# Another schedule for the stage between ratio attention and the layers

### Which function is being tuned?

```python
# x: (1, 4096, 256) f32; everything is float32
sa, ca, ga, sb, cb, gb = six vectors of 256 made from L0_c and L0_wmod
h = _layernorm(x) * (1 + ca) + sa
q, k, v = split(h @ w_qkv + b_qkv)            # 16 heads of 16
q, k = elu(q) + 1, elu(k) + 1
attn = (rope(q) @ rope(k).T / (q @ k.T)) @ v
x = x + ga * (attn @ w_out + b_out)           # <- the stage that is changed
h = _layernorm(x) * (1 + cb) + sb             # <- the stage that is changed
x = x + gb * two_layers(h)    # each: windowed attention over 128 tokens, gated MLP
```

### What was edited?

It writes the eight chunks out instead of looping and spreads a chunk over four turns and a lead-in one (loads and pair sums run up to four turns ahead of the normalisation). ps_y and cen get two buffers. ScalarE adds gate x b_out to xT ahead of time; VectorE then adds gate x projection to xT in place, in one operation for each half (no gated, no xs, no copy back). GpSimd adds the two halves of x and of the squares, so the mean and the variance take one matmul each. exp(-0.5 ln) goes to PSUM. ScalarE, not VectorE, does the final scale and shift. w_out is loaded after the first chunk, and a load waits for the two pair sums of the chunk two before it.

```diff
         o01 = sb("o01", [P, DH, CH])
         o23 = sb("o23", [P, DH, CH])
         oT = sb("oT", [P, DH, CH])
-        gated = sb("gated", [P, DH, CH])
+        hsum = sb("hsum2", [P, CH])
+        cen = sb("cen2", [P, 2, DH, CH])
+        sq = sb("sq2", [P, DH, CH])
+        sqsum = sb("sqsum2", [P, CH])
+        lnv = sb("lnv2", [P, CH])
         normed = sb("normed2", [P, DH, CH])
-        xs = sb("xs2", [P, DH, CH])
-        cen = sb("cen2", [P, DH, CH])
-        sq = sb("sq2", [P, DH, CH])
-        lnv = sb("lnv2", [P, CH])
-        rstd = sb("rstd2", [P, CH])
-        ps_y = t.enter_context(nc.psum_tensor("ps_y", [P, DH, CH], F32))
+        bias = sb("bias2", [P, DH])
+        ps_y = t.enter_context(nc.psum_tensor("ps_y", [P, 2, DH, CH], F32))
         ps_s = t.enter_context(nc.psum_tensor("ps_s2", [P, 2, CH], F32))
+        ps_r = t.enter_context(nc.psum_tensor("ps_r2", [P, CH], F32))
         block = t.enter_context(nc.Block())
+        def turns(turn, lowest, highest):
+            for n in range(-highest, NC - lowest):
+                turn(lambda off: n + off if 0 <= n + off < NC else None)
+        def chunk(i):
+            return slice(i * CH, (i + 1) * CH)
 
         @block.sync
         def _(sp):
+            def load(i):
+                if i >= 2:
+                    sp.wait_ge(s["pair_a"], i - 1 + ONE)
+                    sp.wait_ge(s["pair_b"], i - 1 + ONE)
+                for g in range(GROUPS):
+                    sp.dma_start(og[:, i % 2, g], groups_in[g, :, chunk(i)].rearrange("(h p) n -> p h n", p=P))\
+                      .then_inc(s[f"o_loaded{i % 2}"], 16)
+            load(0)
             sp.dma_start(w[:], a["L0_attn_w_out"].rearrange("(h p) n -> p h n", p=P)).then_inc(s["w_loaded"], 16)
-            with sp.Fori(0, NC // 2) as i2:
-                for b in range(2):
-                    i = i2 * 2 + b
-                    sp.wait_ge(s["o_ready"], i2 * 2 + ONE)
-                    for g in range(GROUPS):
-                        sp.dma_start(og[:, b, g], groups_in[g, :, ds(i * CH, CH)].rearrange("(h p) n -> p h n", p=P))\
-                          .then_inc(s[f"o_loaded{b}"], 16)
+            for i in range(1, NC):
+                load(i)
             weights.load_window(sp, 0)
             weights.wait_window(sp)
 
-        def chunks(eng, turn):
-            with eng.Fori(0, NC // 2 - 1) as i2:
-                for b in range(2):
-                    turn(i2 * 2 + b, i2 * 2 + (b + 1), (i2 * 2 + (b + 2), b, i2 + 1))
-            turn(NC - 2, NC - 1, None)
-            turn(NC - 1, None, None)
         @block.gpsimd
         def _(pool):
-            def sum_pair(i, b, i2):
-                pool.wait_ge(s[f"o_loaded{b}"], i2 * (16 * GROUPS) + 16 * GROUPS + ONE)
-                pool.wait_ge(s["o_ready"], i + ONE)
-                nc.gpsimd.tensor_tensor(o23[:], og[:, b, 2], og[:, b, 3], ALU.add).then_inc(s["pair_b"], 1)
-            def turn(i, nxt, ahead):
-                if ahead:
-                    sum_pair(*ahead)
-            nc.gpsimd.memset(f0[:, :, 0:1], 0.0).then_inc(s["zeroed"], 1)
-            nc.gpsimd.memset(f0[:, :, 1 + N:], 0.0).then_inc(s["zeroed"], 1)
-            sum_pair(0, 0, 0)
-            sum_pair(1, 1, 0)
-            chunks(pool, turn)
+            def sum_pair(i):
+                if i is not None:
+                    pool.wait_ge(s[f"o_loaded{i % 2}"], (i // 2 + 1) * 16 * GROUPS + ONE)
+                    if i:
+                        pool.wait_ge(s["o_ready"], i + ONE)
+                    nc.gpsimd.tensor_tensor(o23[:], og[:, i % 2, 2], og[:, i % 2, 3], ALU.add).then_inc(s["pair_b"], 1)
+            def sum_halves(i):
+                if i is not None:
+                    pool.wait_ge(s["x_ready"], i * DH + DH + ONE)
+                    if i:
+                        pool.wait_ge(s["mean_done"], i + ONE)
+                    nc.gpsimd.tensor_tensor(hsum[:], xT[:, 0, chunk(i)], xT[:, 1, chunk(i)], ALU.add).then_inc(s["hsum_ready"], 1)
+            def sum_squares(i):
+                if i is not None:
+                    pool.wait_ge(s["sq_ready"], i + 1 + ONE)
+                    if i:
+                        pool.wait_ge(s["var_done"], i + ONE)
+                    nc.gpsimd.tensor_tensor(sqsum[:], sq[:, 0, :], sq[:, 1, :], ALU.add).then_inc(s["sqsum_ready"], 1)
+            def turn(at):
+                sum_pair(at(3))
+                sum_halves(at(1))
+                sum_squares(at(0))
+            nc.gpsimd.memset(f0[:, :, 0:1], 0.0)
+            nc.gpsimd.memset(f0[:, :, 1 + N:], 0.0)
+            turns(turn, 0, 3)
 
         @block.tensor
         def _(pe):
             def project(i):
-                pe.wait_ge(s["o_ready"], i + 1 + ONE)
-                pe.wait_ge(s["gate_done"], i * DH + ONE)
-                for m in range(DH):
-                    for k in range(DH):
-                        mm = nc.tensor.matmul(ps_y[:, m, :], w[:, k, m * P:(m + 1) * P], oT[:, k, :],
-                                              start=(k == 0), stop=(k == DH - 1))
-                mm.then_inc(s["y_done"], 1)
+                if i is not None:
+                    pe.wait_ge(s["o_ready"], i + 1 + ONE)
+                    if i >= 2:
+                        pe.wait_ge(s["x_ready"], (i - 1) * DH + ONE)
+                    for m in range(DH):
+                        for k in range(DH):
+                            mm = nc.tensor.matmul(ps_y[:, i % 2, m, :], w[:, k, m * P:(m + 1) * P], oT[:, k, :],
+                                                  start=(k == 0), stop=(k == DH - 1))
+                    mm.then_inc(s["y_done"], 1)
 
             def mean(i):
-                pe.wait_ge(s["x_ready"], i + 1 + ONE)
-                pe.wait_ge(s["cen_ready"], i + ONE)
-                for m in range(DH):
-                    mm = nc.tensor.matmul(ps_s[:, 0, :], c.mean_w[:], xs[:, m, :], start=(m == 0), stop=(m == DH - 1))
-                mm.then_inc(s["mean_done"], 1)
-            def turn(i, nxt, ahead):
-                if nxt is not None:
-                    project(nxt)
-                pe.wait_ge(s["sq_ready"], i + 1 + ONE)
-                pe.wait_ge(s["ln_done"], i + ONE)
-                for m in range(DH):
-                    mm = nc.tensor.matmul(ps_s[:, 1, :], c.mean_w[:], sq[:, m, :], start=(m == 0), stop=(m == DH - 1))
-                mm.then_inc(s["var_done"], 1)
-                if nxt is not None:
-                    mean(nxt)
+                if i is not None:
+                    pe.wait_ge(s["hsum_ready"], i + 1 + ONE)
+                    if i:
+                        pe.wait_ge(s["cen_ready"], i + ONE)
+                    nc.tensor.matmul(ps_s[:, 0, :], c.mean_w[:], hsum[:], start=True, stop=True).then_inc(s["mean_done"], 1)
+            def variance(i):
+                if i is not None:
+                    pe.wait_ge(s["sqsum_ready"], i + 1 + ONE)
+                    if i:
+                        pe.wait_ge(s["ln_done"], i + ONE)
+                    nc.tensor.matmul(ps_s[:, 1, :], c.mean_w[:], sqsum[:], start=True, stop=True).then_inc(s["var_done"], 1)
+            def turn(at):
+                project(at(2))
+                mean(at(1))
+                variance(at(0))
 
             pe.wait_ge(s["w_loaded"], 16 + ONE)
-            project(0)
-            mean(0)
-            chunks(pe, turn)
+            turns(turn, 0, 2)
 
         @block.scalar
         def _(act):
+            def add_bias(i):
+                if i is not None:
+                    for m in range(DH):
+                        nc.scalar.activation(xT[:, m, chunk(i)], xT[:, m, chunk(i)], ACT.Identity, bias=bias[:, m:m + 1])\
+                          .then_inc(s["x_biased"], 1)
+            def square(i):
+                if i is not None:
+                    act.wait_ge(s["cen_ready"], i + 1 + ONE)
+                    if i:
+                        act.wait_ge(s["sqsum_ready"], i + ONE)
+                    nc.scalar.activation(sq[:], cen[:, i % 2], ACT.Square).then_inc(s["sq_ready"], 1)
+            def deviation(i):
+                if i is not None:
+                    act.wait_ge(s["var_done"], i + 1 + ONE)
+                    nc.scalar.activation(lnv[:], ps_s[:, 1, :], ACT.Ln, bias=c.eps[:, 0:1]).then_inc(s["ln_done"], 1)
+                    act.wait_ge(s["ln_done"], i + 1 + ONE)
+                    if i:
+                        act.wait_ge(s["norm_done"], i + ONE)
+                    nc.scalar.activation(ps_r[:], lnv[:], ACT.Exp, scale=-0.5).then_inc(s["rstd_ready"], 1)
+            def modulate(i):
+                if i is not None:
+                    act.wait_ge(s["norm_done"], i + 1 + ONE)
+                    for m in range(DH):
+                        nc.scalar.activation(f0[:, m, 1 + i * CH:1 + (i + 1) * CH], normed[:, m, :], ACT.Identity,
+                                             scale=c.mod[:, 4, m:m + 1], bias=c.mod[:, 3, m:m + 1]).then_inc(s["out_ready"], 1)
+            def turn(at):
```

(94 more changed lines are left out.)

### What did one profiled run look like?

How to read it: one execution, slowest core, us unless ns; L and a number is a source line. 1 busy time by engine, 2 the same in 40 slices (tenths; PEclk the granted TensorE clock), 3 DMA queues, 4 the chain that set the end, 5 groups by cost and what they waited for, 6 DMA issues and landing times. The chain is left out here.

```text
span 4509.2 us, 144939 instructions
## 1 busy us (share of the span) xinstructions
PE 4334.0 (96%) x49300; PEld 2050.1 (45%) x49300; DVE 3814.8 (85%) x5704; ACT 3410.0 (76%) x4607; POOL 3225.1 (72%) x2142
## 2 busy tenths in 40 slices
PE   8899999999999999999999999769999998999899
PEld 5344444444444444444444444326666344666443
DVE  6899999999999999999999999758887326888433
ACT  6799999999999999999999999626665233666432
POOL 5899999999999999999999999624443112444210
PEclk9999999999999999999999999989999999999999
DMA  5501101101101101101101001230000001000000
GB/s 164 179 16 29 32 15 29 31 15 30 30 15 31 30 15 31 29 15 31 29 16 31 29 16 30 73 130 6 5 5 5 17 0 28 5 5 5 1 14 23
DMA packets 136799, 139.34 MB, mean 31 GB/s; under 512 B 43352, under 2 KB 103936, under 8 KB 136704
## 3 DMA queue, kind: packets, MB, share of 16 engines
q1 hardware_dynamic: 136704, 138.27, 10.2%
HBM read 92.05 MB, written 46.14 MB: 31 GB/s over the span
## 5 line engine op out<-in xcount | busy, mean ns | idle before, releaser
L763 POOL TENSOR_TENSOR y<-y 128x1024 f32<-128x1024 f32 x1408 | 2619.8, 1895 | 63.9 <-ACT y L858 63.5
L894 DVE TENSOR_TENSOR wt<-ps_n,y 128x512 f32<-128x512 f32 x4096 | 2607.4, 686 | 36.5 <-PE ps_n L781 17.3
L858 ACT ACTIVATE y<-ps_d 128x1024 f32<-128x1024 f32 x2048 | 1991.3, 1032 | 174.5 <-PE ps_d L781 97.6
L781 PE MATMUL ps_n<-qr,kr 96*32 96x512 bf16 x16384 | 1424.7, 380 | 0.0
L781 PE MATMUL ps_d<-qf,kf 96*32 96x512 bf16 x16416 | 1245.2, 379 | 14.4 <-PEq L136 14.4
L801 PE MATMUL ps_o<-wt,v_pair 128*32 128x512 f32 x8200 | 1064.6, 594 | 6.9 <-DVE wt L894 0.5
L781 PEld LDWEIGHTS ps_n<-qr,kr 96*32 96x32 bf16 x16384 | 434.1, 95 | 813.8 <-DVE wt L894 584.6
L781 PEld LDWEIGHTS ps_d<-qf,kf 96*32 96x32 bf16 x16416 | 437.4, 96 | 602.1 <-issue 255.5
L866 ACT ACTIVATE y<-y 128x1024 f32<-128x1024 f32 x640 | 681.7, 1065 | 0.0
L1229 POOL TENSOR_TENSOR wa_pr<-wa_pr,wa_rden 128x1024 f32<-128x1024 f32 x64 | 121.3, 1895 | 504.4 <-DVE wa_rden L1470 504.4
L1256 PE MATMUL wa_ps_p<-w_qkv_l,wa_hst 128*128 128x512 f32 x768 | 355.1, 599 | 16.3 <-POOL wa_hst L1208 14.5
(11 more groups left out here) (156 smaller groups left out, 3846.4 us busy)
## 6 DMA issues: line engine op xcount, KB each, us to landing
qk_parts<-p SPq DMA_DIRECT2D x48, 512.0 KB, 3.9
value_groups<-osb SPq DMA_DIRECT2D x512, 32.0 KB, 1.6
og<-value_groups SPq DMA_DIRECT2D x32, 512.0 KB, 7.6
kf<-qk_parts SPq DMA_DIRECT2D x64, 96.0 KB
kr<-qk_parts SPq DMA_DIRECT2D x64, 96.0 KB
qf<-qk_parts SPq DMA_DIRECT2D x128, 48.0 KB
qr<-qk_parts SPq DMA_DIRECT2D x128, 48.0 KB
xn<-in_L_attn_x SPq DMA_DIRECT2D x8, 512.0 KB, 4.7
```

What stands on the lines that cost most here:

```text
L763: nc.gpsimd.tensor_tensor(y[:, r], y[:, r], y[:, r], ALU.mult).then_inc(sq_pool, 1)
L781: mm = nc.tensor.matmul(out[COLS * g:COLS * (g + 1)], stationary[:, at + COLS * g:at + COLS * (g + 1)], moving, start=True, stop=True)
L858: nc.scalar.activation(y[:, u % YRING], ps_d[:, u % 2], ACT.Abs_reciprocal_sqrt).then_inc(rsqrt_done, 1)
L894: nc.vector.tensor_tensor(wt[:, tile % WRING, :], ps_n[:, tile % NRING, :], y[:, u % YRING, tile % 2, :], ALU.mult).then_inc(w_ready, 1)
```

### How long did it take before?

| what | value |
|---|---|
| median of 3 runs | 4509.37 us |
| the profiled execution's own time | 4511.0 us |
| its span | 4509.2 us |
| TensorE clock granted, mean over the span | 0.984 |
| TensorE busy / VectorE busy, whole span | 4334.0 / 3814.8 us |
| first instruction of the stage | 2895.6 us from the span's start |
| first instruction of the next stage | 3028.07 us |
| projection of chunk 0, of chunk 7 | start at 2910.70, at 3008.90 us |
| loads, 2922 to 2936 us and 2979 to 2994 us | 300 and 337 GB/s |
| stage: TensorE busy from 2910.7 to 3014.3 us | 67.68 of 103.60 us, clock 0.85 |

### What happened to the run time?

Faster: a run takes 1.0% less time than it did.

The changed kernel takes 4465.03 us (median of 4 runs, 4463.15 to 4468.01) where the kernel before takes 4509.57 us (4 runs, 4508.93 to 4512.32): 44.5 us less, a ratio of 0.9899 with a 95% interval of 0.9887 to 0.9911. The profiled execution of after took 4463.15 us. Its span is 4461.4 us.

The account below looks back on a forecast made before the run. The prediction took a chain from oT through the projection back to oT to bound the stage. Seven turns falling from 14.0 to 7.5 us save 46 us, lead-in and tail unchanged: 4509.4 - 46 = 4463 us, between 4453 and 4480.

Parts of the forecast that it names:

- a chain and not a busy engine: Old kernel's stage: oT, projection 6.73 us, gated 1.53, xs, normed, f, pair sum, next oT set a turn of about 14 us.
- The turn: 7.5 us predicted: Changed loop, one chunk: 7.5 us taken, above limits of 5.5 to 6.5 us, the clock deciding how far above.
- 6.5 us for the chain at full clock: Changed loop: projection 3.4 us, residual two operations of 0.75, oT 1.23, handing over some 0.3, together 6.5 us.
- GpSimd's pair, put at 2.7 us: Changed loop, GpSimd: its pair 2.7 us a turn, beside about 2.8 us for two sums of halves.
- Four limits of a turn: Changed loop: chain 6.5 us, VectorE 6.4, GpSimd 2.7 plus about 2.8, loads 6.3; TensorE 5.1 at full clock, 10.2 at half.
- The loads, put at 6.3: Changed loop, loads: 2.1 MB at some 330 GB/s take 6.3 us a turn.
- The tail: From the last projection's end to the next stage: stays near 13.5 us, GpSimd's additions replacing matmuls and ScalarE's modulation VectorE's.
- the lead-in: Stage start to first projection: as before, about 15 us, so no gain counted.
- 46 from the turns alone: The loop's seven turns: each falls from 14.0 to 7.5 us, saving 46 us, the whole forecast gain.
- The way to a slower kernel: Changed loop: program-order waits line up one chunk's chain, about 19 us a turn, giving 4544 us; chance of slower 0.02.

### Why the prediction came close, and which of its terms missed

**What bounded the stage.** The prediction said that a chain and not a busy engine set the turn of the loop (one chunk of 512 tokens): oT (VectorE's sum of the four groups), projection on TensorE, the residual's three operations on VectorE, then normalisation, modulation and the pair sum, and the next oT. The runs bear this out, with one link missing. Moving only VectorE's sum of the groups ahead of the normalisation, in the old kernel, gave 15.0 us (4510.3 to 4495.3). Releasing each chunk's loads by itself as well gave 23.0 us in all: the loads in pairs stood right behind the chain, and the prediction had not looked at their release. Putting VectorE's sum behind the normalisation again in the changed kernel cost 23.7 us (4465.0 to 4488.7).

**The main cause of the 44.5 us** is that chain's shortening from 14.0 to 7.4 us a chunk (7.1 once settled), and it has two halves of like size. One is order: normalisation and modulation no longer stand between a projection and the next oT, and loads no longer come in pairs (23.0 us without removing one operation). The clock is a part of this half: the first seven projections, the same matmuls, took 38.1 us together before and 29.1 with the new order and loads, so up to 9.0 of the 23.0 us came from TensorE's clock; it was not changed by itself. The other half, the remaining 21.5, is less work on VectorE, whose operations with the new order and loads filled a turn of 10.6 us. Of that, the residual in one operation for each half instead of three in all was worth 10.3 us, and the modulation on ScalarE about 5.6 us, each measured by putting it back alone; the 5.6 us that are left were not given to a single edit, and prices taken from the changed kernel need not add up to a gain over the old one. The two GpSimd additions of halves were worth nothing (4463.0 us without them, 4465.0 with). The two buffers of ps_y and cen, the exponential to PSUM and w_out's later load were not tried alone. For the exponential the traces give a hint: with its result in SBUF a normalisation that met GpSimd's pair took 3.08 us, with it in PSUM 1.21.

**The turn: 7.5 us predicted, 7.44 measured as a mean of seven.** The mean is right for partly wrong reasons, and so partly by luck. The prediction had 6.5 us for the chain at full clock and put the rest on the clock. The first two turns are indeed slow by it, 8.79 and 7.83 us with projections of 6.15 and 5.19. The other five are 7.1 us at clock 1.00, so there 0.6 us is not the clock. It is VectorE's oT, 1.98 us instead of 1.23, because it starts while GpSimd adds the squares. With those additions gone oT took 1.22. In the same way GpSimd's pair, put at 2.7 us, took 3.41 because VectorE's pair sum runs beside it; it took 2.35 with no such sum beside it. The Trainium skill's page "SBUF — State Buffer", in "Who interferes with whom", says that a VectorE instruction with two inputs in SBUF and a GpSimd instruction that reads SBUF exclude each other, and that whichever comes first holds the port. This trace agrees: oT ends 1.09 us after GpSimd's sum of squares, and the residual, with one input in PSUM, keeps its 1.41 us beside GpSimd's sum of halves.

**Four limits of a turn "between 5.5 and 6.5 us"**, said the prediction. VectorE, put at 6.4 us, was busy 6.79 in a settled turn of 7.10 and idle for 0.20 at the longest. GpSimd, put at 5.5, took 5.95 (3.41, 1.27, 1.27), and its next pair could start only when oT ended, 1.09 us after its last sum: this loop too is 7.1 us, and the prediction did not have it. TensorE, put at 5.1 us at full clock, was busy 5.91. The loads, put at 6.3, were no limit: no settled turn shows a wait for them.

**The tail was mis-sized.** The prediction kept 13.5 us from the last projection's end to the next stage. It was 13.8 before and 16.8 after. The timeline near the end of the stage, whose next stage begins at 2980.10:

```profile
2967.75 1.22 DVE L1089 TENSOR_TENSOR cen<-xT,ps_s 128x1024 f32<-128x1024 f32 x1
...
2969.90 0.69 ACT L1032 ACTIVATE lnv<-ps_s,eps 128x512 f32<-128x512 f32 x1 [0.73 <-PE ps_s L1004]
...
2971.16 1.04 ACT L1027 ACTIVATE sq<-cen 128x1024 f32<-128x1024 f32 x1
...
2973.59 2.07 PE L1004 MATMUL ps_s<-sqsum,mean_w 128*128 128x512 f32 x2 [3.73 <-POOL sqsum L968]
```

The last chunk is centred at 2968.97, but its squares are taken only at 2971.16, since ScalarE's program puts the deviation of the chunk before it first, and that waits for its variance. That is 2.2 us. The last two variance matmuls then take 2.07 us instead of 1.12, at a granted clock of 0.50 after 3.73 us of idle TensorE. The tail's 3.0 us were made up by two gains that the prediction left out: 1.7 in the last projection, at full clock, and 1.5 in the lead-in (the stage's start to the first projection), where w_out no longer goes ahead of the first chunk (13.0 to 13.3 us in the four variants of the changed kernel, 15.0 and 14.6 in the two of the old one). That these cancel is luck: in the two profiled executions the stage got 46.3 us shorter, and the prediction had 46 from the turns alone. The medians differ by 44.5 us, and so the 2 us between the predicted 4463 and 4465.03 lie in the spread of the executions and in no term of the sum.

**The way to a slower kernel**, in the prediction, was that the waits line up a whole chunk's chain of 19 us in each turn. Nothing of it showed: with a chunk spread over four turns, each of VectorE's operations in a settled turn found its input ready, but for 0.20 us before the residual.

### What carries over to other kernels?

Where no engine is full, write down the loop that goes from an operation back to itself through the other engines. Move off it, by program order, what does not belong to it. Then look at what stands right behind it (here the release of the loads, then the sum of VectorE's own operations), since the next limit shows only when the one before it is gone. Once an engine has no gap left, only shorter or fewer operations help. Each is then worth what it adds to a turn, its waits included, times the turns in which it stands: the residual's three operations, put back, added 1.13 us to a settled turn and 10.3 us in all, and the modulation 1.83 us, but in four turns only. Before giving GpSimd additions, look at which VectorE operations with two SBUF inputs they will meet: here four spared matmuls were paid for by a longer oT.

### What did the hardware show?

- Two ordinary float32 operations, one on each of VectorE and GpSimd, both with two SBUF inputs, hardly overlapped: the one that started second was longer by most of the wait (VectorE 1.98 against 1.22 us, GpSimd 3.41 against 2.35 us). A normalisation with its second input in SBUF took 3.08 us beside GpSimd's pair, and 1.21 with that input in PSUM. VectorE's scale and shift from SBUF to SBUF waited in the same way, 2.85 us against 1.0 for two.
- TensorE's clock followed its gaps. With 1.1 us idle before the mean and at most 0.1 before the variance and the projection, the granted clock was 1.00 through five turns, and a projection took 3.70 us. With the same operations in the other order and 3.80 us or more idle before it, the clock was 0.83, and a projection took 5.3 to 6.7 us. The shorter chain was thus paid back twice here, by its own length and by the matmuls on it.
